# Reduction loads of w1 and w2 in float32 from another queue, and twice the weight buffers

**Trace summary.** The page is one execution under the profiler, slowest core; times in us unless marked ns, Lnnn a source line. Parts: engine busy times, 40 slices in busy tenths (PEclk is TensorE's granted clock), DMA queues, the critical chain, the costliest instruction groups (busy, mean ns, idle before and its releaser), DMA issues.

```text
span 3926.7 us, 42499 instructions; the slowest of 8 cores (3877.0 to 3926.7 us)
## 1 busy us (share of the span) xinstructions
PE 3117.1 (79%) x13724; PEld 1378.1 (35%) x13724; DVE 1266.8 (32%) x2088; ACT 1394.6 (36%) x1796; POOL 246.3 (6%) x420
## 2 busy tenths in 40 slices
PE   3443444346866799999899837999899999998998
PEld 0111111113432344444344303444444444443443
DVE  1622222223856422222233323113712222222322
ACT  1000000000710466666566510002706666665654
POOL 2200000000000000000011121000000000000010
PEclk9967777778578899999999958998599999999988
DMA  4544334434089544444366532442134444444654
GB/s 65 93 79 79 71 75 80 80 71 80 2 209 279 188 150 150 152 155 156 135 203 211 161 61 49 75 76 38 46 64 148 156 157 150 150 150 149 197 178 129
DMA packets 115864, 481.02 MB, mean 122 GB/s; under 512 B 14145, under 2 KB 14274, under 8 KB 93122
## 3 DMA queue, kind: packets, MB, share of 16 engines
q0 software_dynamic: 45952, 155.21, 20.6%
q1 hardware_dynamic: 47810, 184.67, 13.8%
q10 hardware_dynamic: 21888, 138.42, 10.4%
HBM read 583.11 MB, written 16.78 MB: 153 GB/s over the span
## 4 chain that ended last, share of the span: by engine, by line
PE 72%; DMA 12%; DVE 5%; issue 5%; ACT 3%; DVEq 1%; POOLq 1%; POOL 0%; SPq 0%; ACTq 0%
PE wacc L490 19%; PE px L826 16%; PE px L729 16%; PE px L738 15%; DMA gpcw<-w 4%; DMA pcst<-wk 3%; PE wacc L610 3%; DMA pcst<-wq 2%; DVE gcols L285 2%; DMA pcst<-wv 2%; ACT ao_sb L581 1%; DVEq L201 1%; PE pAV L568 1%; ACT sqb L373 1%; PE pssum L388 1%
## 5 line engine op out<-in xcount | busy, mean ns | idle before, releaser
L490 PE MATMUL wacc<-xn,pcst 128*128 128x512 bf16 x3072 | 736.3, 405 | 546.3 <-DMA pcst<-wk 189.7
L826 PE MATMUL px<-hid,q 128*128 128x512 bf16 x2816 | 644.0, 395 | 21.0 <-DVE q L812 21.0
L490 PEld LDWEIGHTS wacc<-xn,pcst 128*128 128x128 bf16 x3072 | 313.5, 103 | 971.2 <-issue 657.1
L729 PE MATMUL px<-xn,q 128*128 128x512 bf16 x2816 | 626.6, 381 | 10.7 <-DVE q L720 10.7
L738 PE MATMUL px<-xn,q 128*128 128x512 bf16 x2816 | 622.1, 379 | 0.0
L720 DVE TENSOR_TENSOR q<-q,qsbt 128x2048 bf16<-128x2048 bf16 x176 | 215.6, 1225 | 895.0 <-ACT q L714 895.0
L714 ACT ACTIVATE q<-wsl,bneg 128x2048 bf16<-128x2048 f32 x172 | 344.3, 2002 | 443.9 <-PE px L738 259.2
L541 ACT ACT_TABLE_LOAD x2 | 2.6, 1283 | 1296.9 <-DVE tmpw L532 1296.9
L826 PEld LDWEIGHTS px<-hid,q 128*128 128x128 bf16 x2816 | 283.8, 101 | 381.2 <-issue 129.6
L729 PEld LDWEIGHTS px<-xn,q 128*128 128x128 bf16 x2816 | 276.3, 98 | 346.5 <-issue 17.1
L738 PEld LDWEIGHTS px<-xn,q 128*128 128x128 bf16 x2816 | 275.7, 98 | 332.1
(11 more groups left out here) (74 smaller groups left out, 1750.2 us busy)
## 6 DMA issues: line engine op xcount, KB each, us to landing
wsl<-w SPq DMA_DIRECT2D x86, 1024.0 KB, 6.4
wsl<-w ACTq DMA_DIRECT2D x86, 1024.0 KB, 5.3
gs<-w POOLq DMA_DIRECT2D x88, 512.0 KB, 7.7
gpcw<-w SPq DMA_DIRECT2D x176, 256.0 KB, 11.9
w3sl<-w SPq DMA_DIRECT2D x64, 704.0 KB, 5.4
w3sl<-w ACTq DMA_DIRECT2D x64, 704.0 KB, 5.4
pcst<-wq POOLq DMA_DIRECT2D x32, 512.0 KB, 7.0
pcst<-wk POOLq DMA_DIRECT2D x32, 512.0 KB, 6.4
```

The source lines that it names most:

```text
L490: op("tensor", lambda e, b=b, i=i, n0=n0: e.matmul(out=pacc[b % 2][:, n0:n0 + NW512], lhsT=pcst[b % 4][:, i * 128:(i + 1) * 128], rhs=xn[: ...
L729: op("tensor", lambda e, j=j, i=i, n0=n0: e.matmul(out=px1[j % 2][:, n0:n0 + NW512], lhsT=q12[0][:, i * 128:(i + 1) * 128], rhs=xn[:, i, n ...
L826: op("tensor", lambda e, j=j, i=i, t=t, n0=n0: e.matmul(out=px3[j % 2][:, n0:n0 + NW512], lhsT=q3sl[t % 3][:, (i % KHQ) * 128:(i % KHQ + 1 ...
```

**Timings so far.**

- time before, median of 3 runs: 4321.45 us
- lowest and highest of the 3: 4105.65 and 4339.66 us
- time of the profiled execution: 3928.28 us
- its span, slowest core (spans of the eight): 3926.7 us (3877.0 to 3926.7)
- TensorE busy: 3117.1 us, 79%
- VectorE, ScalarE, GpSimd busy: 32%, 36%, 6%
- chain that ended last, TensorE: 72%
- the same, DMA: 12%
- bytes moved by the core's DMA engines: 481.02 MB, mean 122 GB/s

**Task.**

```python
xn = _layernorm(x, axis=-1)
q, k, v = xn @ Wq.T, xn @ Wk.T, xn @ Wv.T       # as [tokens, 16 heads, 128]
scores = einsum('bshd,bsgd->bshg', q, k) / sqrt(128)
s = einsum('bshg,bsgd->bshd', softmax(scores), v) @ Wo.T
gamma = mean(abs(w));  Q(w) = clip(round(w / (gamma + 1e-8)), -1, 1)
hidden = sigmoid(xn @ Q(w1).T) * (xn @ Q(w2).T)
x + s * silu(hidden @ Q(w3).T)
```

**Patch.** The 88 tiles of w1 and w2 are loaded by SyncE's queue instead of GpSimd's. They arrive as float32 instead of being cast to bfloat16, in two buffers for each matrix instead of four, in the same space, so that four instead of eight are ahead. The Q/K/V weights get eight buffers instead of four, in space that belongs to the attention's output; a load into one of them waits for the block that used it seven blocks before the newest one, instead of three.

```diff
-    pcst = [at(f"pcst{i}", ao_off + i * D * 2, [128, D], BF16) for i in range(4)]
+    pcst = [at(f"pcst{i}", ao_off + i * D * 2, [128, D], BF16) for i in range(8 if 8 * D * 2 <= qsz else 4)]
+    NPC = len(pcst)
...
-    gs1 = [at(f"gs1_{i}", gam1_off + i * D * 2, [128, D], BF16) for i in range(4)]
-    gs2 = [at(f"gs2_{i}", gam2_off + i * D * 2, [128, D], BF16) for i in range(4)]
+    gs1 = [at(f"gs1_{i}", gam1_off + i * D * 4, [128, D], F32) for i in range(2)]
+    gs2 = [at(f"gs2_{i}", gam2_off + i * D * 4, [128, D], F32) for i in range(2)]
...
-        wl = list(extra_wl) + ([(sGRU, k - 7)] if k - 7 > 0 else [])
-        Q1V[k] = dma("gpsimd", buf[:], ap, sem, wl=wl)
+        wl = list(extra_wl) + ([(sGRU, k - 3)] if k - 3 > 0 else [])
+        Q1V[k] = dma("sync", buf[:], ap, sem, wl=wl)
...
-            while Q1["load"] < min(k + 8, NQ1):
+            while Q1["load"] < min(k + 4, NQ1):
...
-            for b in range(min(4, 3 * KD)):
+            for b in range(min(NPC, 3 * KD)):
...
-                          (sAOE, prev["AOE"])]
-                pcv[b] = dma("gpsimd", pcst[b % 4][:], wds[b][b % KD], sPCp[b % 4], wl=wl)
+                          (sAOE, prev["AOE"]), (sWMM, prev["WMM"])]
+                pcv[b] = dma("gpsimd", pcst[b % NPC][:], wds[b][b % KD], sPCp[b % NPC], wl=wl)
...
-                        wl = [(sPMM, bPMM + b - 3)]
-                        vc = dma("gpsimd", pcst[b % 4][:], wd[j], sPCp[b % 4], wl=wl)
+                        wl = [(sPMM, bPMM + b - (NPC - 1))]
+                        vc = dma("gpsimd", pcst[b % NPC][:], wd[j], sPCp[b % NPC], wl=wl)
```

More of the change, by code:

```diff
@@ L209, in build_program @@
     sGPW = [mksem(f"gpw{i}") for i in range(NR3)]
-    sGS1 = [mksem(f"g1s{i}") for i in range(4)]
-    sGS2 = [mksem(f"g2s{i}") for i in range(4)]
+    sGS1 = [mksem(f"g1s{i}") for i in range(2)]
+    sGS2 = [mksem(f"g2s{i}") for i in range(2)]
     sGRU = mksem("gru")
@@ L224, in build_program @@
     sLAP = mksem("lap")
-    sPCp = [mksem(f"pcp{i}") for i in range(4)]
+    sPCp = [mksem(f"pcp{i}") for i in range(8)]
     sWCp = [mksem(f"wcp{i}") for i in range(4)]
@@ L260, in build_program @@
     for j in range(KH):
-        q1info.append((d_w1[j], gs1[j % 4], sGS1[j % 4], gcols1[j:j + 1] if False else gcols1, j))
-        q1info.append((d_w2[j], gs2[j % 4], sGS2[j % 4], gcols2, j))
+        q1info.append((d_w1[j], gs1[j % 2], sGS1[j % 2], gcols1[j:j + 1] if False else gcols1, j))
+        q1info.append((d_w2[j], gs2[j % 2], sGS2[j % 2], gcols2, j))
     NQ1 = len(q1info)
@@ L480, in build_program @@
                     else:
-                        wl = [(sPMM, bPMM + b - 3)]
-                        vc = dma("gpsimd", pcst[b % 4][:], wd[j], sPCp[b % 4], wl=wl)
-                    wl = [(sPCp[b % 4], vc), (sPEV, bPEV + b - 1)]
+                        wl = [(sPMM, bPMM + b - (NPC - 1))]
+                        vc = dma("gpsimd", pcst[b % NPC][:], wd[j], sPCp[b % NPC], wl=wl)
+                    wl = [(sPCp[b % NPC], vc), (sPEV, bPEV + b - 1)]
                     if b == 0:
@@ L491, in build_program @@
                                 out=pacc[b % 2][:, n0:n0 + NW512],
-                                lhsT=pcst[b % 4][:, i * 128:(i + 1) * 128],
+                                lhsT=pcst[b % NPC][:, i * 128:(i + 1) * 128],
                                 rhs=xn[:, i, n0:n0 + NW512],
```

**Predicted.** The prediction took a chain ending in late weight loads to bound the first Q/K/V stage; 37 x (20.5 - 9.6) = 403 us off gave 3525, 3703 or 3918 us by base, and it expected 3850 us, range 3500 to 3950.

**Effect.** The kernel now needs 10.8% less time.

The changed kernel takes 3480.27 us (median of 9 runs). Against the kernel before the ratio is 0.8921, with a 95% interval of 0.8909 to 0.8933: 10.8% faster, about 420 us. Some executions of either kernel take some per cent longer while the cores of a die show a lower granted clock, among them, by their length, the three of the kernel before that are quoted above (4105.65 to 4339.66 us) and one of the nine after (3937.18 us); the ratios and all other times from here on are of the rest, 3899 to 3905 us for the kernel before.

What follows compares the result with a forecast made beforehand.

Steps and rivals of the forecast that it cites:

- a chain of matmuls, copy, reduction, issue and load bounds the first Q/K/V stage, in 37 blocks: First Q/K/V stage: weights queue behind a waiting reduction load, so 37 blocks take about 20.5 us, TensorE working 8.65.
- DMA becomes the limit, at 9.0 to 10.2 us a block, 9.6 in the middle: Same blocks after the change: 2.62 MB each at 257 to 292 GB/s, slower than TensorE's 6.8 us.
- VectorE reduces float32 as fast as bfloat16: VectorE in these blocks: 1.2 us of copy and 4.5 us of reductions, if float32 input reduces as fast.
- the sum is 403 us off the end: First Q/K/V stage: 37 blocks, each falling from 20.5 to 9.6 us, take 403 us off.
- The 10 us that the first four blocks were to give back: First four blocks, now also fed by DMA, may lose about 10 us; earlier starts of the loads return as much.
- the time is 3850 us, between 3500 and 3950: Whole kernel: expected time and range; chances 0.95 faster by over 2%, 0.03 within 2%, 0.02 slower.
- three bases: Times before that the saving was taken from: profiled execution gives 3525 us, median 3918 us, lowest time 3703 us.
- doubled reads on eight cores might halve the DMA rate and leave the time at 4320 us: Strongest way not to become faster: rate halves to 128 GB/s, a block stays at 20.5 us; no chance of its own.
- the sum's rate: DMA in these blocks: 257 GB/s at a share of 0.88 in the busiest mixed stage, 292 GB/s at full share.

**Why the prediction was right in its mechanism and too high in its time.**

The main cause of the measured outcome is the order of issue in one queue. GpSimd's queue runs in program order, and the weights of a block stood behind a reduction load that could not start until the block before was through the matmuls, the copy and a reduction. So in 37 of the 48 blocks no weights were loaded ahead, and TensorE waited 453 us for them. Shown: with the loads of w1 and w2 put back into that queue alone, the changed kernel takes 3873 to 3887 us against 3478 to 3483; with the kernel before altered only so that weights are issued three blocks earlier in the same queue, it takes 3473 to 3476 us.

- **That a chain of matmuls, copy, reduction, issue and load bounds the first Q/K/V stage, in 37 blocks:** right. No wait for weights is left, 66 us of waits for copies stand in their place, and the stage fell from 856.3 to 426.5 us.
- **That DMA becomes the limit, at 9.0 to 10.2 us a block, 9.6 in the middle:** right in kind, at the lower end in size. From the first to the last of the 88 reductions it is 391 us, 9.0 us for two, at a DMA share of 1.00 and 281 GB/s (9.3 us a block in mid-stage). With only half of each tile of w1 and w2 loaded and the same work on VectorE the kernel falls to 3391 to 3393 us, and TensorE is busy for 336 of the stage's 344 us; so the loads hold the block at 9 us. They do it through VectorE's program order: what TensorE waits for is a copy, and the copy stands behind a reduction that waits for its tile. Whether copies ahead of the reductions, with the last loads left to the attention stage (118 us at a DMA share of 0.08), would shorten the stage was not tried.
- **That VectorE reduces float32 as fast as bfloat16:** right, 2.29 us against 2.28.
- **That the sum is 403 us off the end:** close; the measured times differ by 420. The mis-sized term is the block: at 9.0 instead of 9.6 us, 37 blocks give 22 us more. The 10 us that the first four blocks were to give back did not come: the first seven blocks ran without a wait, in 51.3 us. But 6 us that the sum did not name were lost ahead of them: the first reduction tiles now load at the start, together with x, and the first Q/K/V matmul begins at 139.3 instead of 133.2 us. It begins at 139.4 with four weight buffers, at 136.8 with half of each tile, and at 133.3 with these loads back in GpSimd's queue.
- **That the time is 3850 us, between 3500 and 3950:** too high; the measured 3480 lies under the range. The step that failed is the base: "I expect the time near the upper part of that", from a median before of 4321 us. Taken from the profiled execution, the prediction's own sum was 3525 us, 1.3% over the measured time. The kernel before takes 3899 to 3905 us in the executions that the change is compared with, and the span of 3926.7 us that lay in the page was the better base. As a share of the median that it started from the forecast is 3850 / 4321 = 0.891, next to the measured ratio of 0.892, but that is luck: 403 of 4321 us make 0.907, and 3850 was chosen between three bases.
- **That doubled reads on eight cores might halve the DMA rate and leave the time at 4320 us:** did not happen; the stage moved 281 GB/s. And what doubled was only what is written: both kernels read 583.11 MB from HBM, because the casting load had read float32 as well. The sum was made with the bytes moved, 2.62 instead of 1.57 MB a block; by that rule the kernel with only the order changed would need 5.4 us of DMA a block (1.57 MB at 292 GB/s), but it needs 9.3 us in mid-stage as well. So the sum's rate fitted this mix of loads and is no rule for casting loads.

So of the three parts of the change, moving the loads to SyncE's queue did the work; the float32 tiles came with it, and no cost of theirs shows, since the kernel that still casts is as fast; the eight buffers are worth 8 us at most (3487 to 3490 us with four).

The Trainium skill, "DMA: Bandwidth & Descriptors", section "Issuing engines are not separate DMA queues", says that issuing from several engines saves only the time that the sequencer takes to start a transfer. The runs agree as far as the transfers go, 3473 to 3476 us with all loads in one queue, in the better order, against 3478 to 3483 with two. But the time in which a queue waits for a buffer counts too where critical loads stand behind it, and here that was over 400 us.

**What to carry to other kernels.**

Where one queue issues two streams of loads, look at what the load ahead of the critical one waits for: the prefetch is as deep as that wait allows, whatever number of buffers the critical stream has. Before moving a stream to another queue or adding buffers, try to issue the critical load earlier in program order; it gave the whole gain here with six new lines in place of five. And take the base of a forecast from the execution that the rows come from, as its sum does.

**What the runs showed of the hardware that was not expected.**

A casting load costs DMA by what it reads, not by what it writes. The kernel with only the order changed filled the DMA engines (share 1.04) while moving 170 GB/s; the changed kernel filled them (1.01) with 282 GB/s. Counted by float32 read, as twice the bytes of a casting load, it is 2 x 50.89 MB in 300 us, 339 GB/s, for the one, and 88.04 + 2 x 20.97 MB in 390 us, 333 GB/s, for the other (the DMA queues of the first from 200 to 500 us, then of the second from 150 to 540 us: packets, MB, share of 16 engines; q0 is the casting queue):

```profile
q0 software_dynamic: 13977, 50.89, 103.4%
```

```profile
q1 hardware_dynamic: 12087, 88.04, 67.1%
q0 software_dynamic: 5760, 20.97, 33.0%
```

Two more pairs of rows bear this out. In one queue, GpSimd's, a packet took as long whether it was cast or not. The share, times 16 engines and the stretch, over the packets makes 0.32 us in the kernel before (all loads cast, 167 to 960 us) and 0.30 us in the changed kernel with its float32 loads put back there (200 to 800 us), though a mean packet of the second writes 6.1 KB instead of 3.6:

```profile
q0 software_dynamic: 17031, 61.97, 42.3%
```

```profile
q0 software_dynamic: 12434, 75.27, 39.4%
```

And with only half of each float32 tile loaded, a packet that writes as much as a casting one took less time: from 200 to 440 us it is 0.21 us a packet on q1, which reads 4 KB of a row, and 0.34 us on q0, which reads 8 KB:

```profile
q1 hardware_dynamic: 10075, 36.69, 56.3%
q0 software_dynamic: 4770, 17.34, 42.6%
```

The Trainium skill, "HBM Reference", section "Specifications (TRN2)", gives about 358 GB/s to a core when both cores of a pair stream. The measured 333 to 339 GB/s lie a little under it, but whether HBM or the core's DMA engines set them was not tried and stays open.

TensorE's clock went with the gaps before a block, but not in step with their length: a block of 32 matmuls took 8.65 us where TensorE had waited 11.80 us, 9.36 us where it had waited 5.21, 7.07 us where it had waited 1.99, and two blocks after a wait of 0.19 us took 13.97 us, 7.0 each. In the first chunk's Q/K/V stage the mean granted clock rose from 0.74 to 0.93 and the same matmuls took 43 us less. The sum had no term for this; since DMA limits the changed kernel's blocks, no run shows what it is worth by itself.
